# Layers 2 and 3 of a metaformer: feed-forward steps moved among the slots of the gathers, and GpSimd's roots at other places in its queue

## The chip, the cores and the metric

One NeuronCore of a Trainium2 chip runs the whole program in one launch. The metric is the device time of one execution in microseconds (us), as the median of repeated runs. The engines are TensorE (PE; its weight loads are PEld), VectorE (DVE), ScalarE (ACT), GpSimd (POOL) and SyncE (SP). Each works through its own queue of instructions in order, and they meet at semaphores.

## The reference, cut to what matters

The network has four layers on a tensor of 4 x 64 x 48 x 48; each adds a convolution-like mixing and then a feed-forward. The change touches the second half of layer 2 and of layer 3.

```python
# layer 2: deformable depthwise convolution (nine bilinear samples a pixel), then a mixture of eight experts
sampled = _bilinear_gather(xp, y, xc)
x = x + jnp.einsum('bckhw,ck->bchw', sampled, dw_w.reshape(C, K * K))
...
probs = jax.nn.softmax(ln(x) @ gate_w + gate_b)            # the two best experts of each token count
h = jax.nn.gelu(xf @ w1 + bb1, approximate=False);  out += we[:, None] * (h @ w2 + bb2)
# layer 3: deformable convolution (nine bilinear samples, masked, with a full 64 x 64 product each) ...
out = jnp.einsum('bgckhw,ogck->bohw', v * m[:, :, None], wg) + b[None, :, None, None]
# ... then a feed-forward of the best tokens: weights = ln(x) @ wr + br; top half of each image
h = jax.nn.gelu(ln(x) @ w1 + b1);  y = (h @ w2 + b2) * weights
processed + ln(x)
```

## The kernel before, in words

The 9216 tokens lie as 128 partitions x 72 slots of 64 channels in the tile X. Eight slots make a chunk; there are nine chunks (NCH = 9, CH = 8, S = 72).

**Gathering.** `Gather` (from L1896) serves both stages. For each slot GpSimd issues nine indirect DMAs (L1918), one for each sample point, each bringing four corner rows into one of four row buffers (NBUF = 4). Ahead of a slot GpSimd waits until its buffer was read (`read`, L1915). ScalarE stages a chunk's weights in PSUM (`stage`, L1926), and VectorE multiplies the rows with them (`weigh`, L1936).

**Layer-2 stage** (names l2f_..., `mixture_ffn` with `sampling`). TensorE sums the four corners of a slot (L1968); VectorE multiplies with the depthwise weights, reduces and adds to X (`finish`, L1979 to L1983). The sampling runs two chunks ahead of the feed-forward (AHEAD = 2): while chunk i is fed forward, slots of chunk i + 2 are sampled, one at each of the eight places k of `combine`. Ahead of that, at the start of the stage, slots 0 to 15 are sampled alone; VectorE then normalises chunk 0, and waits for its logits, their softmax and the choice of experts (`shift`, `gate`). At the head of chunk i VectorE runs the whole `norm` of chunk i + 1: mean, centred values, variance, a wait for GpSimd's root (the power -0.5, L934), scale, and a split into a high and a low part (L84, L1002). TensorE turns these parts at k = 1 and 2, and makes logits at k = 3 to 6; `shift` (L1015 to L1018) follows at k = 6 and `gate` (L1025 to L1038) behind the chunk. `down` at L1193 and L1195 are an expert's output products, `up` at L1185 and L1186 the hidden ones. The table of layer 3 is normalised alongside (`following`, L667 to L688).

**Layer-3 stage** (names l3g_..., `sample_and_feed`). VectorE weighs and reduces a slot (L1936, L1942). TensorE turns it (L2215), ScalarE copies it (L2260, L2261), TensorE makes the products with the taps (L2223), and VectorE adds them to X (`add`, L2329). PE, ACT and DVE run a hardware loop over the chunks. Behind the eight slots of a chunk, VectorE runs `norm`: a copy (L2309), the mean (L2310), the variance (to L2315), a wait for GpSimd's root (L2188), scale and split. Then TensorE turns the tokens (L2228), makes the router's logits (L2233), the hidden units (L2240) and the outputs (L2246, 32 matmul records in a chunk), all in one piece ahead of the next chunk's slots. The outputs of chunk c are stored during chunk c + 1 (L2297, L2302).

**GpSimd's order** is written out by hand. In layer 2: slots 0 to 16, root 0, slots 17 and 18, root 1, then eight slots and a root in turn. In layer 3: three slots, then eight slots and a root in turn, so that root c stands behind slot 8c + 10. A root that waits for VectorE holds up all gathers behind it.

After layer 3's stage, `select` finds the best tokens by a search on VectorE, and `store_tokens` writes the result.

Of the kernel before, what the change touches and what calls it, by code (L numbers as in the profile page):

```python
# [17 lines left out]
F32R = mybir.dt.float32r  # L18
# [6 lines left out]
P = 128  # L25
# [817 lines left out]
def mixture_ffn(nc, name, X, ident, rev_rank, A, layer, sampling_of=None, points_of=None, table_of=None):  # L843
# [7 lines left out]
    with Stage(nc, name) as st:  # L851
# [66 lines left out]
        def _(pool):  # L918
# [19 lines left out]
            if sampling:  # L938
                gather = sampling.gather
                gather.open(pool)  # L940
                gather.pool(pool, range(0, AHEAD * CH + 1))
                for c in range(NORM_AHEAD):
                    root(c)
                gather.pool(pool, range(AHEAD * CH + 1, AHEAD * CH + NBUF - 1))
                for i in range(sampled_chunks - 1):
                    root(i + 1)
                    gather.pool(pool, range((i + AHEAD) * CH + NBUF - 1, (i + AHEAD + 1) * CH + NBUF - 1))
                root(sampled_chunks)
                gather.pool(pool, range((NCH - 1) * CH + NBUF - 1, S))
            else:  # L950
                for c in range(NORM_AHEAD):
                    root(c)
# [12 lines left out]
        def _(dve):  # L965
# [75 lines left out]
            def combine(i, sample, last_chunk):  # L1041
# [8 lines left out]
                next_after = dict(zip((1, 4, 7), next_steps))  # L1050
                for k in range(CH):
# [10 lines left out]
                    if k == 6 and not last_chunk:  # L1062
                        shift(i + 1)
# [52 lines left out]
            def chunk(i, sample, last_chunk=False):  # L1116
# [24 lines left out]
        def _(pe):  # L1141
# [56 lines left out]
            TURN_LATE = 2 if NT_BUF == 1 else 1  # L1198
            HIDDEN_AT = (range(0, 2), range(2, 4), range(4, 6), range(6, 8)) if points else (range(0, 3), range(3, 6), range(6, 8), ())
            LOGITS_AT = {3: range(0, 2), 4: range(2, 4), 5: range(4, 6), 6: range(6, 8)}  # L1200

            def chunk(i, sample, last_chunk=False):

                for k in range(CH):
# [14 lines left out]
                    if k == 1:  # L1219
                        pe.wait_ge(s["logits_read"], i + 1)  # L1220
                        turn(i + 1, 0)
# [20 lines left out]
        def _(act):  # L1242
# [26 lines left out]
            def chunk(i, stage):  # L1269
# [3 lines left out]
                for e in range(E_N):  # L1273
# [3 lines left out]
                    if e == E_N // 2 - 1:  # L1277
# [738 lines left out]
def deformable_conv_and_selective_ffn(nc, X, xn, table, written, ident, A):  # L2016

    with Stage(nc, "l3") as keep:
# [108 lines left out]
        with Stage(nc, "l3f") as ffn:  # L2127
            y_late = ffn.sb("y", [P, CH + S, C])
            w_late = ffn.sb("w", [P, CH + S])
            y, w = y_late[:, CH:], w_late[:, CH:]  # L2130
            tables = {n: ffn.sb(n, shape, dt) for n, (shape, dt) in SEARCH_TABLES.items()}
            sample_and_feed(nc, X, ident, table, index, weight, taps_w, bias, xn, y_late, w_late, tables, A)
# [3 lines left out]
def sample_and_feed(nc, X, ident, table, index, weight, taps_w, bias, xn, y_late, w_late, tables, A):  # L2136
# [5 lines left out]
    with Stage(nc, "l3g") as st:  # L2142
# [14 lines left out]
        ps_t = [st.ps(f"turn{n}", [P, 2 * BANK]) for n in range(2)]  # L2157
# [3 lines left out]
        s = {n: st.sem(n) for n in ("w_read", "w_made", "load", "table", "biased", "split", "cleared", "turned", "copied", "made", "added", "const", "dve", "var", "rstd", "parts",  # L2161
# [20 lines left out]
        def _(pool):  # L2182
# [16 lines left out]
        def _(pe):  # L2199
            pe.sem_inc(s["made"], 2)  # L2200
            pe.sem_inc(s["tokens"], 1)
            pe.sem_inc(s["y"], 1)
            pe.sem_inc(s["w_made"], 1)
            pe.wait_ge(s["load"], LOADS)
            pe.wait_ge(s["split"], 3)
            pe.wait_ge(s["cleared"], 2)
            with pe.Fori(0, NCH) as i:
                for k in range(CH):
                    at = i * CH + k
                    v = g.sampled[k % 2][:].rearrange("p k c -> p (k c)")  # L2210
                    pe.wait_ge(g.read, at + 1 + NBUF)
                    pe.wait_ge(s["copied"], at + 1)
                    for m in range(NPAIR):
                        cols = slice(m * P, min((m + 1) * P, K2 * C))
# [315 lines left out]
```

## Time and profile before

| | us |
|---|---|
| median of 3 runs (3823.52 to 3824.07) | 3823.83 |
| the profiled execution | 3821.71 |
| its span, first to last instruction | 3819.8 |
| layer-2 stage: first gather issued, last gather issued | 1686.1, 2540.6 |
| layer-3 stage: first gather issued, last gather issued | 2830.6, 3666.8 |

All durations are from that one profiled execution. A row of a timeline gives start, duration, engine, line and operation, output and inputs, and in brackets how long the engine had stood idle and what released it. "issue" is idle time for which the profile shows no wait. Matmul rows are merged; a few matmul records can be missing. PEclk is TensorE's granted clock as a share of its 2.4 GHz; 0.50 is its other level, 1.2 GHz.

### The profile page before, as it was taken

How to read it: one execution, taken by the hardware profiler on the slowest of the kernel's cores; microseconds unless marked ns; L12 is line 12 of the kernel's file. 1: busy time of each engine (PE TensorE's matmuls, PEld its weight loads, DVE VectorE, ACT ScalarE, POOL GpSimd, SP SyncE). 2: the span in 40 equal slices, each digit the busy share in tenths (PEclk: the TensorE clock that was granted, in tenths of full speed). 3: DMA queues.
4: the chain of work that ended last, by engine and by line, in shares of the span. 5: the costliest groups of instructions: out<-in, count | busy, mean ns of one | idle time of the engine just before them, and what ended most of it. 6: DMA issues, size and time to landing. Idle time of an engine off the chain costs nothing. (4 is left out here: it accounts for less than half of the span.)

```text
span 3819.8 us, 35587 instructions
## 1 busy us (share of the span) xinstructions
PE 2427.2 (64%) x13568; PEld 1869.6 (49%) x13568; DVE 2332.8 (61%) x2895; ACT 809.5 (21%) x1347; POOL 1692.2 (44%) x1499
## 2 busy tenths in 40 slices
PE   2868996980666889925566666686922455444541
PEld 2757995980233579912344444465312344334441
DVE  5982887120799678844466666673054666666656
ACT  1241553002233145400111111112100111111110
POOL 2000002000788511127777777741027777777730
PEclk7986998995889989957788888886965555555555
DMA  1000000005000011123333343331013333333321
GB/s 28 1 1 10 1 1 11 1 10 62 8 0 0 1 37 34 42 73 105 94 100 108 108 118 108 108 87 28 0 54 105 100 102 102 102 102 101 102 57 25
DMA packets 129052, 213.77 MB, mean 56 GB/s; under 512 B 47102, under 2 KB 83350, under 8 KB 128135
## 3 DMA queue, kind: packets, MB, share of 16 engines
q0 software_dynamic: 62208, 169.95, 15.4%
q1 hardware_dynamic: 66695, 41.81, 5.1%
q8 instruction: 96, 1.57, 0.2%
q14 instruction: 53, 0.43, 0.0%
HBM read 184.97 MB, written 26.69 MB: 55 GB/s over the span
## 5 line engine op out<-in xcount | busy, mean ns | idle before, releaser
L1918 POOL DMA_INDIRECT l3g_rows<-l_table,l_index x648 | 627.4, 968 | 196.8 <-issue 195.3
L1918 POOL DMA_INDIRECT l2f_rows<-l_table,l_index x648 | 624.9, 964 | 201.2 <-issue 192.5
L1968 PE MATMUL l2f_ps_sampled<-l2f_rows,ident 128*128 128x512 f32 (+1 forms) x1152 | 378.5, 486 | 218.2 <-DVE l2f_rows L1936 152.1
L1648 POOL TENSOR_TENSOR l1w_point<-l1w_hat_x,l1w_hat_a 128x1296 f32<-128x1296 f32 x100 | 291.6, 2952 | 350.7 <-ACT l1w_hat_x L1609 233.9
L1968 PEld LDWEIGHTS l2f_ps_sampled<-l2f_rows,ident 128*128 128x128 f32 x1152 | 199.9, 209 | 396.8 <-DVE l2f_rows L1936 224.6
L1693 PE MATMUL l1w_ps_acc<-l1w_part,ident 128*128 128x384 f32 x600 | 230.2, 527 | 206.6 <-DVE l1w_part L1668 206.6
L1942 DVE TENSOR_REDUCE l3g_sampled<-l3g_rows 128x576 f32<-128x2304 f32 x72 | 293.3, 4074 | 2.5
L1693 PEld LDWEIGHTS l1w_ps_acc<-l1w_part,ident 128*128 128x128 f32 x600 | 113.2, 201 | 323.5 <-DVE l1w_part L1668 234.8
L1936 DVE TENSOR_TENSOR l2f_rows<-l2f_rows,l2f_ps_near_weight 128x2304 f32<-128x2304 f32 x72 | 183.4, 2547 | 108.5 <-DMA l2f_rows<-l_table,l_index 108.5
L2215 PE MATMUL l3g_ps_turn<-ident,l3g_sampled 128*128 128x128 f32 (+1 forms) x360 | 93.0, 422 | 225.8 <-DVE l3g_sampled L1942 225.8
L2223 PE MATMUL l3g_ps_out<-l_taps_w,l3g_sampled_t 128*128 128x64 f32 (+1 forms) x720 | 182.2, 424 | 61.2 <-ACT l3g_sampled_t L2261 61.2
L1936 DVE TENSOR_TENSOR l3g_rows<-l3g_rows,l3g_ps_near_weight 128x2304 f32<-128x2304 f32 x72 | 183.4, 2547 | 51.3 <-DMA l3g_rows<-l_table,l_index 51.3
L2223 PEld LDWEIGHTS l3g_ps_out<-l_taps_w,l3g_sampled_t 128*128 128x128 f32 (+1 forms) x720 | 160.5, 317 | 101.4 <-ACT l3g_sampled_t L2261 81.2
L1253 ACT ACTIVATE l2f_hidden<-l2f_ps_hidden,l2f_b_t 128x512 f32<-128x512 f32 x144 | 93.5, 685 | 452.5 <-PE l2f_ps_hidden L1186 452.2
L1668 DVE TENSOR_TENSOR l1w_part<-l1w_v_halo,l1w_ps_share 128x1152 f32<-128x1152 f32 x100 | 135.3, 1353 | 75.1 <-DMA l1w_v_halo<-v_image 71.4
L2215 PEld LDWEIGHTS l3g_ps_turn<-ident,l3g_sampled 128*128 128x128 f32 (+1 forms) x360 | 62.6, 208 | 237.0 <-DVE l3g_sampled L1942 164.1
L1195 PEld LDWEIGHTS l2f_ps_expert<-l2f_w,l2f_hidden 128*128 128x128 f32 x1152 | 153.6, 207 | 3.8
L1679 DVE TENSOR_REDUCE l1w_ps_share<-l1w_point 128x144 f32<-128x1296 f32 x100 | 150.3, 1503 | 0.0
L1195 PE MATMUL l2f_ps_expert<-l2f_w,l2f_hidden 128*128 128x64 f32 x1152 | 149.2, 287 | 0.0
L2228 PE MATMUL l3g_ps_turn<-ident,l3g_parts 128*128 128x128 f32 x72 | 17.7, 428 | 203.5 <-DVE l3g_parts L2321 203.5
L1195 PEld LDWEIGHTS l1f_ps_expert<-l1f_w,l1f_hidden 128*128 128x128 f32 x1152 | 139.7, 191 | 5.6
L1195 PEld LDWEIGHTS l0f_ps_expert<-l0f_w,l0f_hidden 128*128 128x128 f32 x1152 | 139.9, 192 | 3.8
(533 smaller groups left out, 5142.7 us busy)
## 6 DMA issues: line engine op xcount, KB each, us to landing
l2f_rows<-l_table,l_index POOLq DMA_INDIRECT x648, 2.8
l3g_rows<-l_table,l_index POOLq DMA_INDIRECT x648
l_table<-l2x_xp SPq DMA_DIRECT2D x24, 320.0 KB
l_table<-late_xn SPq DMA_DIRECT2D x24, 320.0 KB
l1w_v_halo<-v_image SPq DMA_DIRECT2D x16, 320.0 KB
l_table<-l1f_next_zeros SPq DMA_DIRECT2D x4, 648.0 KB
load_x_channels<-in_x SPq DMA_DIRECT2D x4, 576.0 KB
v_image<-l1a_v SPq DMA_DIRECT2D x16, 144.0 KB
```

The lines of the kernel that those rows point to most:

```text
L1195: mm = pe.matmul(ps_y[k % 2][:, e], hidden[:, e, k * P:(k + 1) * P], w2[:, e], start=False, stop=(e == E_N - 1))
L1253: act.activation(hidden[:, e, half * BANK:(half + 1) * BANK], ps_h[e % NH_BUF][:], ACT.Gelu, bias=b1_t[:, e:e + 1])\
L1648: pool.tensor_tensor(point[n % 2][:], hat_x[e][:], hat_a[(q * N + d) % 2][:], ALU.mult).then_inc(s["point"], 1)
L1668: dve.tensor_tensor(part[n % 2][:].rearrange("p (i m c) -> p i m c", i=QR, c=HD), v_h[:, q * QR + d:(q + 1) * QR + d, e * HEADS:(e + BX) * ...
L1679: dve.tensor_reduce(share[:, n % 2 * QS * HEADS:(n % 2 + 1) * QS * HEADS], point[n % 2][:].rearrange("p s (h k) -> p (s h) k", k=K2), AX, ...
L1693: mm = pe.matmul(acc[:, i, 0:BX * C], ident[:], part[n % 2][:, i * BX * C:(i + 1) * BX * C], start=(m == 0), stop=(m == NSTEP - 1))
L1918: pool.indirect_dma_start(out=self.rows[s % NBUF][:, k], out_offset=None, in_=self.table, in_offset=bass.IndirectOffsetOnAxis(ap=self.inde ...
L1936: dve.tensor_tensor(rows, rows, w.unsqueeze(2).to_broadcast([P, K2 * CORNERS, C]), ALU.mult).then_inc(self.weighed, 1)
L1942: return dve.tensor_reduce(self.sampled[n % 2][:], self.rows[n][:].rearrange("p k (r c) -> p k c r", c=C), AX, ALU.add)\
L1968: mm = pe.matmul(out, self.ident[:], self.gather.rows[n][:, points, q * C:(q + 1) * C], start=(q == 0), stop=(q == CORNERS - 1))
L2215: mm = pe.transpose(ps_t[k % 2][0:cols.stop - cols.start, m * P:(m + 1) * P], v[:, cols], ident[:])
L2223: mm = pe.matmul(ps_o[k % 2][:, 0:C], vt[k % 2][rows, m], taps_w[rows, m], start=(m == 0), stop=(m == NPAIR - 1))
```

## The change

Both stages are rearranged. In layer 2, GpSimd's order becomes: slots 0 to 17, root 0, root 1, slots 18 to 25, root 2 and so on, so that root i stands behind slot 8i + 9 from root 1 on. VectorE makes the statistics of chunk i + 1 at the head of chunk i as before, but scales and splits after k = 1; the turns move to k = 2 and 3, the logits to k = 4 to 6, the shift to k = 7, and ScalarE copies the first turned half after all eight hidden units of a half instead of after four.

In layer 3, the hardware loops become straight code. Root c moves to behind slot 8c + 9. The feed-forward of chunk i - 1 is spread over the slots of chunk i: statistics at k = 0, scale and split at k = 1, tokens at k = 2, logits and two hidden units at k = 3, two at k = 4, outputs at k = 5 to 7, stores at k = 4 and, a chunk later, k = 2. The copy ahead of the mean goes, two clears go, the turning banks become one for the slots and one for the feed-forward.

```diff
@@ mixture_ffn, GpSimd @@
-                gather.pool(pool, range(0, AHEAD * CH + 1))
-                for c in range(NORM_AHEAD):
-                    root(c)
-                gather.pool(pool, range(AHEAD * CH + 1, AHEAD * CH + NBUF - 1))
-                for i in range(sampled_chunks - 1):
-                    root(i + 1)
-                    gather.pool(pool, range((i + AHEAD) * CH + NBUF - 1, (i + AHEAD + 1) * CH + NBUF - 1))
-                root(sampled_chunks)
-                gather.pool(pool, range((NCH - 1) * CH + NBUF - 1, S))
+                gather.pool(pool, range(0, AHEAD * CH + 2))
+                root(0)
+                for i in range(1, sampled_chunks + 1):
+                    root(i)
+                    gather.pool(pool, range((i + AHEAD - 1) * CH + 2, min((i + AHEAD) * CH + 2, S)))
@@ combine @@
+                if sampling and not last_chunk:
+                    *stats, rescale, split_again = norm_steps(i + NORM_AHEAD, False)
+                    for step in stats:
+                        step()
+                    after = {1: lambda: (rescale(), split_again())}
-                    if k == 6 and not last_chunk:
+                    if k == (7 if sampling else 6) and not last_chunk:
                         shift(i + 1)
@@ chunk, VectorE @@
-                if sampling and not last_chunk:
-                    norm(i + NORM_AHEAD, False)
-                elif following:
+                if following and last_chunk:
                     follow(i - 1)
@@ mixture_ffn, TensorE @@
-            TURN_LATE = 2 if NT_BUF == 1 else 1
+            TURN_AT, TURN_LATE = (2, 3) if sampling else (1, 1)
-            LOGITS_AT = {3: range(0, 2), 4: range(2, 4), 5: range(4, 6), 6: range(6, 8)}
+            LOGITS_AT = {4: range(0, 2), 5: range(2, 5), 6: range(5, 8)} if sampling else \
+                {3: range(0, 2), 4: range(2, 4), 5: range(4, 6), 6: range(6, 8)}
@@ mixture_ffn, ScalarE @@
-                    if e == E_N // 2 - 1:
+                    if e == (E_N if sampling else E_N // 2) - 1:
@@ sample_and_feed, GpSimd @@
-            g.pool(pool, range(0, NBUF - 1))
             pool.wait_ge(s["const"], 1)
-            for i in range(NCH - 1):
-                g.pool(pool, range(i * CH + NBUF - 1, (i + 1) * CH + NBUF - 1))
-                root(i)
-            g.pool(pool, range((NCH - 1) * CH + NBUF - 1, S))
+            g.pool(pool, range(0, CH + 2))
+            for c in range(NCH - 1):
+                root(c)
+                g.pool(pool, range((c + 1) * CH + 2, min((c + 2) * CH + 2, S)))
             root(NCH - 1)
@@ sample_and_feed, TensorE (behind the taps of slot at = 8 i + k) @@
+                if i and k == 2:
+                    tokens(i - 1)
+                if i and k == 3:
+                    logits(i - 1, at)
+                    up(i - 1, (0, 1))
+                if i and k == 4:
+                    up(i - 1, (2, 3))
+                if i and k >= 5:
+                    down(i - 1, range(3 * (k - 5), min(3 * (k - 4), CH)))
+            tokens(NCH - 1)
+            logits(NCH - 1, S)
+            up(NCH - 1, range(UNITS))
+            down(NCH - 1, range(CH))
@@ sample_and_feed, VectorE @@
-            dve.memset(ps_y[:], 0.0).then_inc(s["cleared"], 1)
-            dve.memset(ps_w, 0.0).then_inc(s["cleared"], 1)
-                link(dve.tensor_scalar(square[:], x, 1.0, None, ALU.mult))
-                link(dve.tensor_reduce(total[:], square[:], AX, ALU.add))
+                link(dve.tensor_reduce(total[:], x, AX, ALU.add))
...
+            for at in range(S):
+                i, k = divmod(at, CH)
+                r, n = divmod(k, NBUF)
+                if at >= 2:
+                    dve.wait_ge(s["copied"], at - 1)
+                g.vector(dve, i * ROUNDS + r, n, k, i)
+                if at:
+                    add(at - 1)
+                if i and k == 0:
+                    stats(i - 1)
+                if i and k == 1:
+                    rescale(i - 1)
+                if i >= 2 and k == 2:
+                    store(i - 2)
+                if i and k == 4:
+                    store_w(i - 1)
+            add(S - 1)
+            stats(NCH - 1)
+            store(NCH - 2)
+            rescale(NCH - 1)
+            store_w(NCH - 1)
+            store(NCH - 1)
```

## Rows read from the trace of the kernel before

**Rows 1.** Groups of GpSimd: line, operation, count, busy, mean ns, idle before
```profile
L1918 POOL DMA_INDIRECT l3g_rows<-l_table,l_index x648 | 627.4, 968 | 196.8 <-issue 195.3 <-DVE l3g_sampled L1942 1.5
L1918 POOL DMA_INDIRECT l2f_rows<-l_table,l_index x648 | 624.9, 964 | 201.2 <-issue 192.5 <-PE l2f_ps_sampled L1968 7.7 <-POOLq L1911 0.9
```
**Rows 2.** Waits of layer 2's stage: waiter, releaser, total us, times, longest
```profile
DVE l2f_xn L994 <- POOL l2f_rstd L934: 111.2, 9, 16.3
...
POOL l2f_rows L1918 <- PE l2f_ps_sampled L1968: 7.7, 12, 1.3
```
**Rows 3.** Timeline, GpSimd: roots 0 and 1 of layer 2
```profile
1885.10 2.93 POOL L934 TENSOR_TENSOR l2f_rstd<-l2f_var,l2f_minus_half 128x16 f32<-128x16 f32 x1 [6.66 <-DVEq L990]
...
1911.32 2.94 POOL L934 TENSOR_TENSOR l2f_rstd<-l2f_var,l2f_minus_half 128x16 f32<-128x16 f32 x1
```
**Rows 4.** Timeline, VectorE: statistics of layer 2's chunk 0, end of chunk 1's
```profile
1881.69 0.69 DVE L976 TENSOR_REDUCE l2f_total<-X 128x8 f32<-128x512 f32 x1
...
1884.79 0.17 DVE L987 TENSOR_SCALAR l2f_var<-l2f_var 128x8 f32<-128x8 f32 x1
...
1905.72 0.17 DVE L987 TENSOR_SCALAR l2f_var<-l2f_var 128x8 f32<-128x8 f32 x1
```
**Rows 5.** Timeline, VectorE: end of layer 2's first chunk, to the next variance
```profile
1971.14 0.21 DVE L1015 TENSOR_TENSOR l2f_prob<-l2f_ps_turn,l2f_gate_b 128x64 f32<-128x64 f32 x1
...
1971.75 0.23 DVE L1018 TENSOR_TENSOR l2f_prob<-l2f_prob,l2f_top 128x64 f32<-128x64 f32 x1
1973.40 2.55 DVE L1936 TENSOR_TENSOR l2f_rows<-l2f_rows,l2f_ps_near_weight 128x2304 f32<-128x2304 f32 x1 [1.43 <-DMA l2f_rows<-l_table,l_index]
...
1992.68 0.19 DVE L684 TENSOR_SCALAR l2f_var<-l2f_var 128x8 f32<-128x8 f32 x1
```
**Rows 6.** Timeline, GpSimd and VectorE: gathers and slots of layer 3's first chunk
```profile
2856.63 0.95 POOL L1918 DMA_INDIRECT l3g_rows<-l_table,l_index  x1 [0.30 <-issue]
...
2859.48 2.55 DVE L1936 TENSOR_TENSOR l3g_rows<-l3g_rows,l3g_ps_near_weight 128x2304 f32<-128x2304 f32 x1 [4.40 <-DMA l3g_rows<-l_table,l_index]
...
2866.03 0.21 DVE L2329 TENSOR_TENSOR X<-X,l3g_ps_out 128x64 f32 x1
...
2938.64 0.22 DVE L2329 TENSOR_TENSOR X<-X,l3g_ps_out 128x64 f32 x1 [4.83 <-PE l3g_ps_out L2223]
2938.89 0.43 DVE L2309 TENSOR_SCALAR l3g_square<-X 128x512 f32 x1
...
2961.27 1.43 POOL L1918 DMA_INDIRECT l3g_rows<-l_table,l_index  x1 [0.18 <-issue]
```
**Rows 7.** Timeline, all engines: last two chunks of layer 3's stage
```profile
3624.44 7.09 PE L2246 MATMUL l3g_ps_y<-l3g_w,l3g_hidden 128*128 128x64 f32 x32 [0.78 <-ACT l3g_hidden L2272]
...
3666.77 0.95 POOL L1918 DMA_INDIRECT l3g_rows<-l_table,l_index  x1 [0.30 <-issue]
...
3670.46 2.54 DVE L1936 TENSOR_TENSOR l3g_rows<-l3g_rows,l3g_ps_near_weight 128x2304 f32<-128x2304 f32 x1
...
3701.12 3.79 PE L2246 MATMUL l3g_ps_y<-l3g_w,l3g_hidden 128*128 128x64 f32 x32 [0.82 <-ACT l3g_hidden L2272]
```
**Rows 8.** Stretches: us, busy us of PE, PEld, DVE, ACT, POOL, PEclk, DMA, GB/s
```profile
2570.00:2600.00 30.00, 22.65 (x165) 20.19 (x163) 19.30 (x40) 11.73 (x18) 0.00 (x0) 0.95 0.05 14
2600.00:2640.00 40.00, 32.55 (x131) 30.08 (x131) 17.49 (x24) 6.43 (x10) 3.36 (x2) 0.50 0.08 20
1686.00:2541.00 855.00, 569.37 (x2490) 367.81 (x2491) 513.14 (x645) 112.44 (x171) 647.84 (x656) 0.81 0.38 108
```
**Rows 9.** Timeline, TensorE: output products of a slot, layer 2's last two chunks
```profile
2588.39 1.89 PE L1195 MATMUL l2f_ps_expert<-l2f_w,l2f_hidden 128*128 128x64 f32 x16
...
2622.52 3.51 PE L1195 MATMUL l2f_ps_expert<-l2f_w,l2f_hidden 128*128 128x64 f32 x16
```
**Rows 10.** Timeline, VectorE and GpSimd: start of layer 3's stage
```profile
2830.47 4.95 DVE L2285 TENSOR_TENSOR X<-X,l_bias 128x4608 f32<-128x4608 f32 x1
...
2830.55 5.77 POOL L1918 DMA_INDIRECT l3g_rows<-l_table,l_index  x1 [0.66 <-issue]
```

More of the change, by code:

```diff
@@ L2156, in sample_and_feed @@
         hidden = st.sb("hidden", [P, NH, CT])
-        ps_t = [st.ps(f"turn{n}", [P, 2 * BANK]) for n in range(2)]
+        ps_t, ps_f = (st.ps(n, [P, 2 * BANK]) for n in ("turn", "feed"))
         ps_o = [st.ps(f"out{n}", [P, BANK]) for n in range(2)]
@@ L2275, in _, with tokens, gelu @@
-            with act.Fori(0, NCH - 1) as i:
-                chunk(i, True)
-            chunk(NCH - 1, False)
+            def tokens(c):
+                act.wait_ge(s["tokens"], c + 1)
+                act.activation(xt[:].bitcast(F32R), ps_f[:], ACT.Copy).then_inc(s["xt"], 1)
+            def gelu(c, units):
+                for u in units:
+                    m, half = divmod(u, 2)
+                    if u == 0 and c:
+                        act.wait_ge(s["y"], c)
+                    act.wait_ge(s["h"], c * UNITS + u + 1)
+                    act.activation(hidden[:, m, half * BANK:(half + 1) * BANK], ps_f[:, half * BANK:(half + 1) * BANK], ACT.Gelu_apprx_tanh,
+                                   bias=b1[:, m:m + 1]).then_inc(s["gelu"], 1)
@@ new lines, in _ @@
+            for at in range(S):
+                i, k = divmod(at, CH)
+                if k == CH - 1 and i + 1 < NCH:
+                    g.stage(act, i + 1)
+                act.wait_ge(s["turned"], at + 1)
+                if at >= 2:
+                    act.wait_ge(s["made"], at - 1)
+                act.activation(vt[at % 2][0:last, NPAIR - 1], ps_t[0:last, (NPAIR - 1) * P:NPAIR * P], ACT.Copy)
+                act.activation(vt[at % 2][:, 0:NPAIR - 1].rearrange("p m n -> p (m n)"), ps_t[:, 0:(NPAIR - 1) * P], ACT.Copy)\
+                   .then_inc(s["copied"], 1)
+                if i and k == 2:
+                    tokens(i - 1)
+                if i and k == 3:
+                    gelu(i - 1, (0, 1))
+                if i and k == 4:
+                    gelu(i - 1, (2, 3))
@@ L2344, in _, with add @@
-            store_w(NCH)
-            store(NCH)
+            def add(at):
+                xs = X[:, at]
+                dve.wait_ge(s["made"], at + 1)
+                dve.tensor_tensor(xs, xs, ps_o[at % 2][:, 0:C], ALU.add).then_inc(s["added"], 1)
+            for at in range(S):
+                i, k = divmod(at, CH)
+                r, n = divmod(k, NBUF)
+                if at >= 2:
+                    dve.wait_ge(s["copied"], at - 1)
+                g.vector(dve, i * ROUNDS + r, n, k, i)
+                if at:
+                    add(at - 1)
[5 more added lines that the diff above has]
+                    store(i - 2)
+                if i and k == 4:
+                    store_w(i - 1)
```

143 lines of the change are left out of this document (54 added, 89 removed).

## The prediction, as put on record before the changed kernel ran

> **What bounds the kernel now.** I read the groups by engine first, restricted to GpSimd. Each gathering stage has 648 indirect DMAs (72 slots of nine), and GpSimd spends nearly 630 us of either stage issuing them, with a further 195 us of "issue" idle between them [rows 1]. So a gather costs 0.95 us plus 0.30 us, 1.25 us in all, and a slot 11.25 us. The reader is to see that almost nothing else holds GpSimd up: in both stages the gathers are the bound, and time can only be won where GpSimd waits or behind the last gather. Next I read GpSimd's timeline for its waits, then VectorE's for what those waits are on. VectorE has the opposite look: in the layer-2 stage it stands 111.2 us in nine waits for GpSimd's root [rows 2], some 16 us in a chunk. That idle is what the eye falls on and what the change takes away, but VectorE has time to spare. The last views are the two tails, where the feed-forward alone remains.
>
> **Layer-2 stage, waits that go.** GpSimd stood 6.66 us ahead of root 0 [rows 3]; with slot 17 (11.25 us) put before that root, the wait is covered. Twelve gathers waited for TensorE to release a row buffer, 7.7 us in all [rows 2]; less the usual 0.30 us each, 12 x 0.30 = 3.6, that is 4.1 us. They come when VectorE starts a chunk three slots late, so I count them as gone. Gain 6.66 + 4.1 = 10.8 us, at worst 6.7 if the buffer waits stay.
>
> **Layer-2 stage, the wait that comes.** The new order is slots 0 to 17, root 0, root 1, slots 18 to 25, root 2 and so on. Between root 0 and root 1 nothing is left. Root 1 needs the variance of chunk 1, and VectorE makes that only after it has used root 0: scale and split, turn, logits, softmax, gate, then the statistics. In the trace root 0 ends at 1885.10 + 2.93 = 1888.03 [rows 3] and the variance of chunk 1 at 1905.72 + 0.17 = 1905.89 [rows 4], 17.86 us later; a variance takes 0.14 us to reach GpSimd (1884.96 [rows 4] to 1885.10 [rows 3]). Before, slots 17 and 18 filled that stretch and root 1 started at 1911.32 [rows 3] without waiting. Now GpSimd stands there for 17.9 + 0.1 = 18.0 us, and slots 18 to 71 are queued behind it. The chain is one of dependences, so nothing shortens it unless TensorE is faster there: bounds 15 and 18. The net so far is 18.0 - 10.8 = +7.2 us.
>
> **Layer-2 stage, the later roots.** Root 2 stands behind slot 25 instead of slot 26. VectorE starts the last slot of a chunk at 1973.40 and has the variance at 1992.68 + 0.19 = 1992.87 [rows 5], 19.47 us later. Moving the shift from slot 6 to slot 7 puts three instructions into that stretch, 1971.14 to 1971.98 [rows 5], 0.84 us, which were hidden by a DMA wait of 1.43 us [rows 5]. So 20.31 us, and 0.14 for the signal. GpSimd reaches the root two slots after the last gather of that slot, 22.5 + 0.95 us; VectorE starts 2.85 us behind a last gather (2856.63 to 2859.48 [rows 6]). That is 2.85 + 20.45 = 23.30 against 23.45: no wait, but 0.15 us of cover only. I take 0; were each of the six late by 0.5, it would be 3 us.
>
> **Layer-2 stage, the tail.** Behind the last gather two chunks of feed-forward are left. The moved shift lies on the path there twice, before each of the last two gates: 2 x 0.84 = +1.7 us. The rest (the variance earlier, the split after slot 1) does not shorten it, since TensorE's products bound it. Layer 2 in all: 7.2 + 1.7 = +8.9 us.
>
> **Layer-3 stage.** Root c moves ahead by a slot, behind slot 8c + 9, and the statistics are made after slot 8c + 8 is weighed and reduced. From the last gather G of slot 8c + 8: VectorE starts 2.85 us later and reaches the add 6.55 us after that (2859.48 to 2866.03 [rows 6]); from the add to the reduction is 0.25 us, with the copy (0.43 us) now gone (2938.64 to 2938.89 [rows 6]); the six statistics take 3.27 us in straight code (1881.69 to 1884.96 [rows 4]); 0.14 for the signal. Sum G + 13.06. GpSimd is at the root at G + 11.25 + 0.95 = G + 12.20. So each of eight roots waits 0.86 us, where none waited. A part is not new: a gather beside VectorE's normalisation takes 1.43 instead of 0.95 us [rows 6], and where the statistics delay a gather today that 0.48 falls into the wait tomorrow. I take 0.38 x 8 = +3.0 us, between 0 and 8 x 0.86 = 6.9. The scale and split no longer hold VectorE for a root, which gains nothing as slots come every 11.25 us. In the tail VectorE began the last slot at 3670.46, while the last gather was issued at 3666.77 [rows 7], so 3666.77 + 2.85 = 3669.62 was possible: 0.84 us of backlog go, and the copy with its gap, 0.46 us. The store of chunk 7 moves into the tail but fits into the wait for the last root. Tail -1.3 us, and layer 3 in all +1.7 us. TensorE's clock can add to it: the 32 output products of a chunk took 3.79 us in the tail and 7.09 us in the chunk before it [rows 7], so 3.3 us if the tail falls to the lower clock.
>
> **The sum.** 8.9 + 1.7 = +10.6 us on the profiled execution: 3821.7 + 10.6 = 3832.3. The median of the runs, 3823.8, lies 2.1 us above that execution, so the forecast for the median is 3834.4 us. About 0.2% (7.6 us) is what a measurement of this kernel can tell from no change.
>
> **Rivals.** (1) *Not slower, by the clock of the last chunk in layer 2.* From 2570 to 2600 us the granted clock is 0.95, from 2600 to 2640 us 0.50, that is the lower level of 1.2 GHz [rows 8]; 16 products of a slot take 1.89 us in the first and 3.51 us in the second [rows 9]. In the second stretch TensorE works 32.6 of 40 us without its clock rising. If it rises here, from the third slot on, 6 x (3.51 - 1.89) = 9.7 us go: +0.9 us, 3824.7. It decides at the third slot of the last chunk. For it: only the phase differs. Against: before the change the same work, behind the same wait, left the clock down. The repeats agree within 0.6 us, so the phase is fixed in one kernel but not across two.
> (2) *GpSimd and VectorE collide more.* The first gather of layer 3 took 5.77 us while an add with two SBUF operands ran for 4.95 us [rows 10]: VectorE holds gathers up. If the gather behind each root stays at 1.43 and the scale, now two slots later, hits another, 0.48 x 15 roots = 7.2 us come on top: 3841.6. The Trainium skill says in "SBUF — State Buffer", Who interferes with whom, that a VectorE instruction with two SBUF inputs contends with a GpSimd instruction that reads SBUF; the first gather agrees with that, and it would speak for this case, as the number of such collisions is not reduced.
> (3) *TensorE becomes the bound of layer 2.* In 855 us it is busy 569 us at a clock of 0.81 [rows 8]. The dense stretches that follow VectorE's waits are spread out by the change. If TensorE then stays at 0.50 throughout, its work takes 569 x 0.81 / 0.50 = 922 us: +67 us, near 3900. Against it: at that clock it would have no gaps left. The Trainium skill ("TensorE: Matmul & The Clock Gate", Loop structure matters more than you think) says that waits between matmuls let the clock drop; by that rule this case would be the likely one, and the granted 0.81 in a stage full of waits bears it out in part only.
> (4) *Faster: the new waits are hidden.* If the chain between the first two roots runs ahead of GpSimd after all, and every later root finds its variance ready, the 18.0 and the 3.0 us drop out: 10.6 - 21.0 = -10.4, 3813.4. It decides at root 1 of layer 2. For it speaks only that no root there waited before, save the first; against it, that two slots of gathers stood between the first two roots, and now none.
>
> **How the numbers follow.** Forecast 0.53, rival 1 0.20, rival 2 0.15, rival 3 0.04, rival 4 0.08. The likeliest gives 3834.4. Its bounds reach from 10.6 - 3.0 (no layer-3 waits) - 3.0 (shorter chain) = +4.6 up to +10.6 + 4.1 + 3.0 + 3.9 + 3.3 if all went badly. The range takes in rival 1 without the layer-3 waits (0.9 - 3.0 = -2.1, 3821.7, and 3820 with some of the shorter chain) and rival 2 with the slow tail (3841.6 + 3.3): 3820 to 3845. Slower by over 0.2%, above 3831.5: most of the forecast (0.44), rivals 2 and 3 (0.19), 0.63. Within 0.2%: the lower part of the forecast (0.09), rival 1 (0.20) and a half-hidden rival 4 (0.01), 0.30. Faster: the rest of rival 4, 0.07.
>
> **What would show it.** In the changed profile: a wait of about 18 us on GpSimd between the first two roots of layer 2, and none ahead of the first; buffer waits near zero; VectorE's waits for roots gone, with as much DMA wait in their place; in layer 3 roots that wait 0.4 to 0.9 us each, and a gathering stretch 3 us longer. The forecast is wrong if the first two roots of layer 2 stand less than 10 us apart, if the last chunk of layer 2 runs at 2.4 GHz, or if gathers no longer follow each other at 1.25 us.

## The result, and the profile after

| | us |
|---|---|
| kernel before, median of 18 runs | 3824.1 (3822.8 to 3829.2) |
| changed kernel, median of 18 runs | 3817.5 (3811.0 to 3821.1) |
| ratio, 95% interval | 0.9981 [0.9975, 0.9987] |
| profiled execution, before and after | 3821.7, 3817.9 |
| its span, before and after | 3819.8, 3815.9 |

The change makes the kernel some 7 us (0.19%) faster. The forecast was 10.6 us slower, and the time lies below its range. I cut both spans at GpSimd's rows: from the first gather of a stage to the end of its last, the tail of layer 2 from there to GpSimd's first memset of the next stage (2541.68 to 2645.91 after), and what lies behind the last gather of layer 3.

| us | before | after | difference | forecast |
|---|---|---|---|---|
| up to layer 2's first gather (code unchanged) | 1686.1 | 1683.2 | -2.9 | 0 |
| layer 2, gathering | 855.5 | 858.5 | +3.0 | +7.2 |
| layer 2, tail | 111.4 | 104.2 | -7.2 | +1.7 |
| between the stages | 177.6 | 177.6 | 0 | 0 |
| layer 3, gathering | 837.2 | 838.9 | +1.7 | +3.0 |
| behind layer 3's last gather | 152.1 | 153.6 | +1.5 | -1.3 |

The first row is chance: in the fifteen traces of this study it lies between 1683.2 and 1687.3 with the same code. The rest follows from a few views. First, the groups of GpSimd, as in [rows 1] (busy, mean ns, idle before):

```profile
L1918 POOL DMA_INDIRECT l3g_rows<-l_table,l_index x648 | 623.0, 961 | 197.0 <-issue 196.3
L1918 POOL DMA_INDIRECT l2f_rows<-l_table,l_index x648 | 620.5, 958 | 197.3 <-issue 190.2
```

The gathers themselves have become shorter by 4.4 us in either stage (624.9 and 627.4 before). Next the waits of layer 2's stage, as in [rows 2]:

```profile
DVE l2f_rows L1936 <- DMA l2f_rows<-l_table,l_index: 271.0, 57, 8.6
...
POOL l2f_rstd L934 <- DVEq L986: 18.0, 1, 18.0
...
DVE l2f_xn L990 <- POOL l2f_rstd L934: 8.5, 1, 8.5
...
POOL l2f_rows L1918 <- PE l2f_ps_sampled L1968: 6.1, 20, 0.3
```

VectorE's 111.2 us of waits for roots are one of 8.5. They have moved into its waits for the DMA, which were 108.5 us before and are 271.0 now; its waits for TensorE's sums of a slot, 89.0 us before and 27.9 now, went the same way. No wait for a row buffer is longer than the usual 0.3 us. In the gathering GpSimd has one long wait, root 1's, of 18 us. Its timeline shows it, and the kind of wait that layer 3 has at its roots:

```profile
1886.71 2.94 POOL L934 TENSOR_TENSOR l2f_rstd<-l2f_var,l2f_minus_half 128x16 f32<-128x16 f32 x1
1907.65 2.90 POOL L934 TENSOR_TENSOR l2f_rstd<-l2f_var,l2f_minus_half 128x16 f32<-128x16 f32 x1 [18.00 <-DVEq L986]
...
2941.78 1.67 POOL L2186 TENSOR_TENSOR l3g_rstd<-l3g_var,l3g_minus_half 128x8 f32<-128x8 f32 x1 [0.83 <-DVEq L2336]
```

So GpSimd's new waits are there as forecast. The gain is in the tail of layer 2. The same two stretches as in [rows 8], and TensorE's output products of the last chunk and of layer 3's tail, as in [rows 9] and [rows 7]:

```profile
2570.00:2600.00 30.00, 26.05 (x168) 23.19 (x166) 15.72 (x31) 9.98 (x15) 0.00 (x0) 0.89 0.10 27
2600.00:2640.00 40.00, 21.20 (x131) 19.26 (x131) 21.52 (x34) 7.83 (x11) 5.79 (x2) 0.67 0.15 39
```
```profile
2605.42 0.79 PE L1184 MATMUL l2f_ps_hidden<-l2f_xt,l2f_w_high 128*128 128x512 f32 x1 [8.75 <-ACT l2f_hidden L1253]
...
2606.87 3.51 PE L1194 MATMUL l2f_ps_expert<-l2f_w,l2f_hidden 128*128 128x64 f32 x16
...
2613.56 2.05 PE L1194 MATMUL l2f_ps_expert<-l2f_w,l2f_hidden 128*128 128x64 f32 x16
...
2616.67 1.89 PE L1194 MATMUL l2f_ps_expert<-l2f_w,l2f_hidden 128*128 128x64 f32 x16
...
3694.39 7.09 PE L2232 MATMUL l3g_ps_y<-l3g_w,l3g_hidden 128*128 128x64 f32 x32 [0.78 <-ACT l3g_hidden L2284]
```

TensorE stands idle behind the first slot of layer 2's last chunk (8.75 us here, 7.87 before). It starts again at 1.2 GHz as before, but from the chunk's third slot on the granted clock is 2.4 GHz: 131 matmul records take 21.20 us of TensorE in place of 32.55 [rows 8]. That is rival 1. Layer 3's tail stands at 1.2 GHz this time (7.09 us for 32 products, 3.79 in [rows 7]).

### The profile page after: what moved, and what is told of

Same layout as the page of the kernel before. It is cut to its first block and busy times, and to the rows that moved or that the text cites. A ratio compares the mean times of both kernels' runs of the same rounds, so it can differ in the third digit from the quotient of the medians.

```text
span 3815.9 us, 34908 instructions
## 1 busy us (share of the span) xinstructions
PE 2492.4 (65%) x13568; PEld 1904.4 (50%) x13568; DVE 2328.2 (61%) x2882; ACT 791.7 (21%) x1332; POOL 1682.9 (44%) x1499
## 5 line engine op out<-in xcount | busy, mean ns | idle before, releaser
L1918 POOL DMA_INDIRECT l2f_rows<-l_table,l_index x648 | 620.5, 958 | 197.3 <-issue 190.2
L1968 PE MATMUL l2f_ps_sampled<-l2f_rows,ident 128*128 128x512 f32 (+1 forms) x1152 | 418.9, 524 | 180.0 <-DVEq L1980 147.0
L1968 PEld LDWEIGHTS l2f_ps_sampled<-l2f_rows,ident 128*128 128x128 f32 x1152 | 215.8, 223 | 387.6 <-issue 197.4
L1936 DVE TENSOR_TENSOR l2f_rows<-l2f_rows,l2f_ps_near_weight 128x2304 f32<-128x2304 f32 x72 | 183.8, 2553 | 272.5 <-DMA l2f_rows<-l_table,l_index 271.0
L1194 PEld LDWEIGHTS l2f_ps_expert<-l2f_w,l2f_hidden 128*128 128x128 f32 x1152 | 145.4, 198 | 3.7
L2294 ACT ACTIVATE l3g_sampled_t<-l3g_ps_turn 64x128 f32<-64x128 f32 x72 | 19.5, 271 | 594.3 <-PE l3g_ps_turn L2244 594.3
L1194 PE MATMUL l2f_ps_expert<-l2f_w,l2f_hidden 128*128 128x64 f32 x1152 | 141.3, 278 | 0.0
```

The source lines that it names most:

```text
L1194: mm = pe.matmul(ps_y[k % 2][:, e], hidden[:, e, k * P:(k + 1) * P], w2[:, e], start=False, stop=(e == E_N - 1))
L1918: pool.indirect_dma_start(out=self.rows[s % NBUF][:, k], out_offset=None, in_=self.table, in_offset=bass.IndirectOffsetOnAxis(ap=self.inde ...
L1936: dve.tensor_tensor(rows, rows, w.unsqueeze(2).to_broadcast([P, K2 * CORNERS, C]), ALU.mult).then_inc(self.weighed, 1)
L1968: mm = pe.matmul(out, self.ident[:], self.gather.rows[n][:, points, q * C:(q + 1) * C], start=(q == 0), stop=(q == CORNERS - 1))
```

## The experiments

Theory from these views: root 1's wait costs its 18 us and is repaid twice, by TensorE's clock in one chunk and by gathers that meet VectorE less. Rivals: the wait is hidden; layer 3 makes the gain; the clock is chance from run to run. Stage times are from each profile, cut as above; "32 products" is the last such row of layer 3's tail.

| kernel | median | ratio to before [95%] | layer 2 gathering | its tail | layer 3 gathering | behind it | 32 products |
|---|---|---|---|---|---|---|---|
| 1 two slots between roots 0 and 1 | 3799.7 | 0.9946 [0.9932, 0.9959] | 842.2 | 101.2 | 836.5 | 153.1 | 7.09 |
| 2 layer 3's roots later | 3807.9 | 0.9965 [0.9953, 0.9978] | 857.5 | 102.2 | 832.8 | 153.2 | 7.09 |
| 3 both | 3791.6 | 0.9920 [0.9907, 0.9934] | 842.0 | 101.2 | 831.1 | 151.3 | 4.76 |
| 4 layer 2's change alone | 3814.4 | 0.9984 [0.9975, 0.9993] | 857.5 | 102.2 | 837.7 | 152.4 | 5.24 |
| 5 layer 3's change alone | 3817.9 | 0.9994 [0.9985, 1.0003] | 852.6 | 111.2 | 836.6 | 153.5 | 7.09 |
| 6 new order, old feed-forward in layer 2 | 3818.0 | 0.9996 [0.9985, 1.0007] | 860.8 | 103.0 | 840.8 | 151.5 | 4.64 |
| 7 before, shift late in each chunk | 3810.1 | 0.9972 [0.9961, 0.9982] | 852.0 | 101.6 | 837.9 | 151.3 | 3.79 |
| 8 after, last shift early | 3814.7 | 0.9981 [0.9973, 0.9990] | 856.3 | 103.9 | 838.9 | 153.6 | 7.09 |
| 9 before, last shift late | 3810.7 | 0.9978 [0.9969, 0.9987] | 854.3 | 101.2 | 836.9 | 152.9 | 4.96 |
| 10 before again (one execution) | 3821.8 | - | 854.6 | 111.3 | 837.8 | 155.3 | 7.09 |
| 11 before, with a pause | 3810.1 | 0.9978 [0.9969, 0.9987] | 852.6 | 100.7 | 836.9 | 151.9 | 3.79 |
| 12 after, scale at once | 3817.2 | 1.0003 [0.9990, 1.0017] | 858.1 | 101.9 | 839.1 | 153.8 | 7.09 |
| 13 before, two slots between roots, last shift late | 3813.0 | 0.9984 [0.9975, 0.9993] | 855.3 | 100.9 | 837.6 | 155.5 | 7.09 |

The kernel before was measured again beside each group of these runs, with medians from 3818.2 to 3821.5, so kernels of different groups are compared by their ratios. Line numbers shift by a few from kernel to kernel.

**1 to 3: the waits are on the path.** Runs 1 and 2 have one edit each, run 3 both:

```diff
                 root(0)
+                gather.pool(pool, range(AHEAD * CH + 2, AHEAD * CH + 4))   # slots 18, 19
                 for i in range(1, sampled_chunks + 1):
                     root(i)
-                    gather.pool(pool, range((i + AHEAD - 1) * CH + 2, min((i + AHEAD) * CH + 2, S)))
+                    gather.pool(pool, range((i + AHEAD - 1) * CH + (4 if i == 1 else 2), min((i + AHEAD) * CH + 2, S)))
@@ layer 3, each root but the last @@
+                late = range((c + 1) * CH + 2, min((c + 1) * CH + 3, S))
+                g.pool(pool, late, range(2))          # two gathers of the next slot
                 root(c)
+                g.pool(pool, late, range(2, K2))      # its other seven, then the slots as before
```

> The changed kernel, with the gathers of slots 18 and 19 put between root 0 and root 1 of layer 2; all else as changed. Theory (the 18.00 us that GpSimd waits for root 1 are on the path, and were paid back elsewhere): the wait goes, VectorE starts the chunk with more slots landed, so some 4 us of row-buffer waits come back as in the kernel before; 3817.5 - 18 + 4 = about 3803, and the first to last gather of layer 2 takes about 844 us in place of 858.5. Rival (the wait is hidden: GpSimd would stand later in any case, behind row buffers): 3816 to 3819. Rival of the clock (the tail of layer 2 gains its 7 us only by phase): the gathering falls as said, but the last chunk shows 3.51 us for 16 output products of a slot in place of 1.89, and the time is about 3811.

> The changed kernel, with each of the eight roots of layer 3 that stand between gathers put behind the second gather of the next slot; layer 2 as changed. Theory (each of these roots waits 0.83 to 0.87 us for the variance, and two gathers of 1.25 us cover that): the eight waits go, 8 x 0.85 = 6.8 us less, and the time is about 3811; VectorE reaches the rescale some 10 us after the slot's last gather, the root ends some 5 us after it, so nothing is late by it. Rival (a gather that falls beside VectorE's statistics is held up by as much as the wait was, as 1.43-us gathers stood behind the roots in the kernel before: 8 x 0.48 = 3.8 us come back): about 3815. Rival (the end of layer 3 is set by VectorE, not by GpSimd): 3817 to 3818.

> Both edits: two slots between the first two roots of layer 2, and layer 3's roots behind the second gather of the next slot. Theory: the gains add, about 3803 - 6.8 = 3797. If the wait for root 1 is hidden: about 3811. If layer 3's waits only change places: about 3803.

GpSimd's timeline in run 1, roots 0 and 1 and the next wait for a row buffer:

```profile
1890.07 2.93 POOL L934 TENSOR_TENSOR l2f_rstd<-l2f_var,l2f_minus_half 128x16 f32<-128x16 f32 x1
...
1916.31 2.94 POOL L934 TENSOR_TENSOR l2f_rstd<-l2f_var,l2f_minus_half 128x16 f32<-128x16 f32 x1
...
1920.55 1.02 POOL L1919 DMA_INDIRECT l2f_rows<-l_table,l_index  x1 [1.30 <-PE l2f_ps_sampled L1969]
```

The wait of 18.00 us is gone, one buffer wait of 1.30 us is what comes back, and the gathering is 842.2 us in place of 858.5, as the theory has it. In run 2 no root between gathers waits, and layer 3 gathers in 832.8 us in place of 838.9. In run 3 the two add up: by the ratio 0.8% or some 30 us below the kernel before, the fastest of all. In the gathering GpSimd's waits for roots count nearly in full (16.3 us less for the 18.00, 6.1 for the 6.1 of layer 3); by the ratios run 1 is some 13 us and run 2 some 6 us below the changed kernel. The rival of hidden waits falls.

**4 and 5: which stage.** Each has one stage as changed and the other as before.

> Layer 2's stage as changed, layer 3's stage as before the change. Theory (the traces put layer 3's gathering at +1.7 us and its tail at +1.5 us, the latter by the lower clock): 3817.5 - 3 = about 3814.5, or 3816 if the tail's clock is by chance. Rival (the gain is made in layer 3, and layer 2 costs the 9 us that were forecast): about 3833, that is 9 above the kernel before. Layer 2's last chunk at 1.89 us per 16 output products if the new arrangement sets its clock.

> Layer 3's stage as changed, layer 2's as before the change: the other half of the split. Theory (layer 2 gave about 6 us, layer 3 costs 1 to 3): 1 to 3 us above the kernel before of the same call; each of seven or eight roots of layer 3 waits 0.84 us; the gathering of layer 3 takes about 838.5 us against 837.2. In layer 2's tail the 16 output products of a slot take 3.51 us throughout the last chunk, as in the trace of before, if the arrangement sets the clock; if it is a matter of chance from run to run, they may take 1.89. Rival (layer 3 gains): 3 us or more below the kernel before.

Layer 2's change alone has nearly the whole gain (0.9984). Layer 3's interval takes in no change, so the 2.3 us that its ratio gives as a gain (I expected a loss of 1 to 3) are not told apart from nothing; its gathering is 836.6 us, where I expected 838.5. Its roots wait as expected (0.84 to 0.89 us in five, 0.24 or 0.25 in three). In its trace layer 2's last chunk stayed at 3.51 us throughout, with the old arrangement, in a second program.

**6: the order without the spread.** Layer 3 as changed; in layer 2 only GpSimd's new order, with the old normalisation, shift, turns and copy.

> The changed kernel with GpSimd's new order in layer 2, but with layer 2's old feed-forward (all eight steps of the normalisation ahead of a chunk, shift at slot 6, turns at slots 1 and 2); layer 3 as changed. Theory (the old steps make VectorE wait for each root and let the scale collide with the gathers behind it, and leave the last chunk at 1.2 GHz): the 18 us wait at root 1 stays, the collisions of before come back (some 4 us), the tail is 7 to 9 us longer: 3817.5 + 11 to 13 = about 3829. Rival (the order of GpSimd alone makes the gain, the spread does nothing): 3816 to 3819. Rival of the clock by chance: 3822.

The 18 us are there, the gathering is 2 to 5 us longer than with the spread, as expected (the gathers alone take 622.9 us, 620.5 in the changed kernel's trace); but the tail is 103.0 us, at 1.89 us from the fourth slot on, and the time 3818. My theory that the spread raised the clock falls: with the new order of GpSimd alone it rises too.

**7 to 9 and 11: what sets the clock of one chunk.** Run 7 is the kernel before with one line of the change, run 9 the same for the last chunk alone, run 8 the changed kernel with this line undone for the last chunk alone, run 11 the kernel before with no instruction moved, but four small ones added:

```diff
-                    if k == 6 and not last_chunk:
+                    if k == (7 if sampling else 6) and not last_chunk:                     # run 7
+                    if k == (7 if sampling and i + 2 == NCH else 6) and not last_chunk:    # run 9
                         shift(i + 1)
@@ run 11 @@
                 if not last_chunk:
+                    if sampling and i + 2 == NCH:
+                        pause = chain(dve, s["pause"])
+                        for _ in range(4):
+                            pause(dve.memset(rest[:], 0.0))       # a chained write of a scratch tile
                     gate(i + 1)
```

> The kernel before, with one edit: in layer 2 the shift of the next chunk's logits behind slot 7 in place of slot 6. The idle time of TensorE ahead of the last chunk was 7.87 us in the trace of before and 8.75 us in that of after, and the last chunk's instructions are the same in both. Theory A (this small delay alone sets where the clock rises): the tail falls from 111.4 to about 103 us, 16 output products take 1.89 us from the third slot on, and the time is 6 to 8 us below the kernel before. Theory B (the spread of chunk 7's products sets it): the tail is 1.7 us longer than before, at 3.51 us, and the time 1 to 2 us above. A shift that meets a wait in every chunk hardly counts, as VectorE has idle time.

> The changed kernel with the shift of the last chunk's logits alone back behind slot 6; all else as changed. Theory A (the small delay ahead of the last chunk sets its clock): TensorE's idle time there falls by about 0.8 us to some 7.9, the last chunk stays at 3.51 us for 16 products, and the time is 6 to 9 us above the changed kernel, about 3825. Theory B (the spread sets it): 1.89 us from the third slot on, and the tail about 0.8 us shorter, 3816.5.

> The kernel before, with the shift moved from slot 6 to slot 7 for the last chunk's logits alone: three instructions of 0.84 us together change place, once. Theory (a delay of under 1 us ahead of the last chunk decides whether TensorE's clock rises in it): the tail of layer 2 falls from 111 to about 102 us, 1.89 us for 16 output products from the third slot on, and the time to about 3811, as with the shift moved in every chunk (3810.06). Rival (moving it in every chunk is needed, as the dense stretches of chunk 7 must come at other times): 3.51 us throughout, and 1 us above the kernel before.

> The kernel before, with four small VectorE instructions that write a scratch tile put ahead of the last chunk's gate: no instruction changes place, the last chunk only starts some 0.7 to 0.9 us later. Theory (only when TensorE starts again after its clock has fallen counts, not which work was moved): the tail falls to about 102 us at 1.89 us from the third slot on, and the time to about 3811. Rival (the place of the shift counts): 3.51 us throughout, the tail 0.8 us longer, and the time that of the kernel before plus 0.8.

**10: the kernel before again.**

> The kernel before, unchanged, for a second look at its trace. Theory (the arrangement, and not chance, leaves the last chunk of layer 2 at 1.2 GHz): all eight slots of the last chunk at 3.51 us, the tail 111 us, as in its first trace and in the one with only layer 3 changed. Rival (chance from run to run): 1.89 us from the third or fourth slot on, the tail 102 to 104 us. Layer 2's gathering, 855.5 and 852.6 us in the two traces of this code, is expected between them.

The pair 10 and 11 shows it best. TensorE's timeline in run 10, and beneath it the stretch of its last chunk (columns as in [rows 8]):

```profile
2597.24 0.79 PE L1185 MATMUL l2f_ps_hidden<-l2f_xt,l2f_w_high 128*128 128x512 f32 x1 [7.86 <-ACT l2f_hidden L1253]
...
2610.92 3.51 PE L1195 MATMUL l2f_ps_expert<-l2f_w,l2f_hidden 128*128 128x64 f32 x16
...
2614.76 3.51 PE L1195 MATMUL l2f_ps_expert<-l2f_w,l2f_hidden 128*128 128x64 f32 x16
```
```profile
2598.00:2630.00 32.00, 31.79 (x131) 29.41 (x129) 12.84 (x16) 4.13 (x6) 1.09 (x1) 0.50 0.09 25
```

and in run 11, with the pause itself on VectorE, and the same stretch:

```profile
2588.88 0.69 DVE L1129 MEMSET l2f_rest<- 128x64 f32 x4
```
```profile
2598.03 0.79 PE L1189 MATMUL l2f_ps_hidden<-l2f_xt,l2f_w_high 128*128 128x512 f32 x1 [8.64 <-ACT l2f_hidden L1257]
...
2606.17 2.24 PE L1199 MATMUL l2f_ps_expert<-l2f_w,l2f_hidden 128*128 128x64 f32 x16
...
2609.47 1.89 PE L1199 MATMUL l2f_ps_expert<-l2f_w,l2f_hidden 128*128 128x64 f32 x16
```
```profile
2598.00:2630.00 32.00, 21.40 (x131) 19.46 (x131) 18.19 (x24) 5.20 (x8) 4.78 (x2) 0.71 0.10 27
```

In run 11 TensorE starts again 0.79 us later than in run 10, after 8.64 us of idle time in place of 7.86, with the same products in the same order. In run 10 the clock stays at 0.50 through the chunk's other seven slots although TensorE is busy 31.79 of 32 us; in run 11 it rises from the third slot on. A pause that does nothing makes the kernel before 0.22% [0.13, 0.31] faster, as much as the whole change does. Moving the shift does the same, in each chunk (run 7) or in the last alone (run 9). So it is not the moved instruction that matters: a delay of under 1 us is enough.

Run 8 limits that. Its idle time is back at 7.87 us, and yet the clock rises:

```profile
2606.53 0.79 PE L1184 MATMUL l2f_ps_hidden<-l2f_xt,l2f_w_high 128*128 128x512 f32 x1 [7.87 <-ACT l2f_hidden L1253]
...
2618.22 1.89 PE L1194 MATMUL l2f_ps_expert<-l2f_w,l2f_hidden 128*128 128x64 f32 x16
```

So the idle time is not the cause by itself; theory A as I put it for that run falls. Layer 2 in the old arrangement stayed at 1.2 GHz in all three traces (before, 5, 10); all twelve traces of another arrangement came up to 2.4 GHz, eleven from the third slot and run 6 from the fourth. So far as fifteen traces tell, it goes with the arrangement and not with chance from run to run. (Single executions of the kernel before without a trace go down to 3807.6 us, 11 us below the median beside them, so the clock may rise there at times; no trace shows it.) What decides in the chip is left open. In the three traces TensorE started again 3.8 to 4.0 us after the granted clock had fallen, in the eleven 4.3 to 5.2 us, in run 6 3.2 us, read from stretches of 1 us.

**12: the scale put back.**

```diff
                     for step in stats:
                         step()
-                    after = {1: lambda: (rescale(), split_again())}
+                    rescale()
+                    split_again()
+                    after = {}
```

> The changed kernel, with the scale and the split of layer 2's normalisation put back straight behind the root, ahead of the chunk, in place of behind slot 1; turns, shift and GpSimd's order as changed. It prices this one part. Theory (the scale collided with the gather behind the root; moving it behind a slot took some 4 us of longer gathers away): the durations of layer 2's gathers above 0.948 us sum to 9 to 11 us in place of 5 to 6, the gathering is 3 to 5 us longer than 857.5 us, and the time is about 3821. Rival (the fall of that sum comes from elsewhere, and VectorE's waits for roots cost nothing): 5 to 6 us, and 3817.

The gathers' durations above 0.948 us sum to 7.1 us (6.7 in the changed kernel's trace, 11.5 in that of before), and the gathering is 858.1 us: my theory falls, the rival is nearer. The gathers behind seven roots take 1.4 us again, but VectorE's statistics lengthen five gathers only, twelve in the trace of run 10. VectorE waits 32.7 us for roots, where the changed kernel has 8.5, and the gathering is as long. The time doesn't decide here (its runs reach from 3814 to 3839 us); the readings are the trace's.

**13: two slots between the roots, without the spread.** Layer 3 as before; layer 2 with the order of run 1, the old feed-forward, and the late last shift of run 9.

> The kernel before with two edits in layer 2 only: GpSimd's order is slots 0 to 17, root 0, slots 18 and 19, root 1, slots 20 to 25, root 2 and so on, and the shift of the last chunk's logits alone goes behind slot 7. The feed-forward is not spread: all eight steps of the normalisation stay ahead of each chunk. Theory (the order of GpSimd and the clock of one chunk are the whole gain; VectorE's waits for roots cost nothing): root 0 no longer waits (6.7 us less), the row-buffer waits lose their 4 us, layer 2's gathering takes 843 to 846 us against 854, its tail 102 us, and the time is about 3800, the same as with the spread (3799.7). Rival (the spread is what keeps the gathers at their pace): the gathering takes 850 us or more and the time is 3806 or more, while VectorE waits some 100 us for roots as before.

GpSimd's timeline, root 1 and the gather behind it (slot 20), and between them VectorE's start on slot 16; beneath, the same start in run 1:

```profile
1913.66 2.94 POOL L934 TENSOR_TENSOR l2f_rstd<-l2f_var,l2f_minus_half 128x16 f32<-128x16 f32 x1
...
1918.43 2.55 DVE L1933 TENSOR_TENSOR l2f_rows<-l2f_rows,l2f_ps_near_weight 128x2304 f32<-128x2304 f32 x1
...
1928.30 1.02 POOL L1915 DMA_INDIRECT l2f_rows<-l_table,l_index  x1 [11.69 <-PE l2f_ps_sampled L1965]
```
```profile
1911.09 2.55 DVE L1937 TENSOR_TENSOR l2f_rows<-l2f_rows,l2f_ps_near_weight 128x2304 f32<-128x2304 f32 x1 [0.22 <-DVE l2f_var L984]
```

The rival holds in the gathering and the time (VectorE waits 48.7 us for roots, though, not some 100): neither root waits, but most of the wait has only changed its name. In the old feed-forward VectorE finishes the normalisation of chunk 1, root included, before it weighs slot 16, and slot 20 needs slot 16's buffer. With the spread (run 1) it weighs slot 16 ahead of that root. The gathering takes 855.3 us, against 842.2 with the spread; 10.4 us of the 13.1 are this wait (11.69 against 1.30), the rest is in gathers that take 623.9 us against 621.2. This is what the spread is worth in the gathering: 2 to 5 us in the changed kernel, where the two roots stand back to back (run 6), and 13 us as soon as two slots stand between them.

## Why the prediction was wrong, step by step

**Waits that go: right.** Root 0 starts without a wait (1886.71), and the twelve long buffer waits are gone.

**The wait that comes: right**, 18.0 forecast, 18.00 measured, and the later roots of layer 2 don't wait (root 2 starts at 2000.99 with no idle time before it). These three terms gave +7.2 us. The time between the gathers of layer 2, roots included, grew from 230.6 to 238.0 us (855.5 - 624.9 and 858.5 - 620.5), +7.4.

**Missed: gathers of unchanged length in layer 2.** There the sum counted instructions and waits only; layer 3's had 0.48 us a root, 3.8 us, for shorter gathers. The gathers' own time fell by 4.4 us in either stage. So layer 2 grew by 3.0 us instead of 7.2. Rival 2 had this term with the wrong sign: it let the gathers behind the roots stay long and the scale hit others besides. But 24 gathers took over 1.1 us in layer 2 before and 13 after, in layer 3 17 and 2. In layer 2 none behind a root is long any more, the statistics lengthen one gather of a chunk where it was mostly two, and the scale lengthens five in all. Run 10, the kernel before again, shows two sorts of such collisions, GpSimd and VectorE:

```profile
1984.51 1.24 POOL L1918 DMA_INDIRECT l2f_rows<-l_table,l_index  x1 [0.30 <-issue]
1986.06 1.24 POOL L1918 DMA_INDIRECT l2f_rows<-l_table,l_index  x1 [0.30 <-issue]
...
2005.55 1.43 POOL L1918 DMA_INDIRECT l2f_rows<-l_table,l_index  x1 [0.19 <-issue]
```
```profile
1984.23 0.69 DVE L672 TENSOR_TENSOR late_xn<-X,l2f_next_total 128x512 f32<-128x512 f32 x1
...
1985.78 0.69 DVE L980 TENSOR_TENSOR l2f_xn<-X,l2f_total 128x512 f32<-128x512 f32 x1
1986.51 0.69 DVE L983 TENSOR_TENSOR l2f_square<-l2f_xn 128x512 f32<-128x512 f32 x1
...
2005.39 0.69 DVE L994 TENSOR_TENSOR l2f_xn<-l2f_xn,l2f_rstd 128x512 f32<-128x512 f32 x1 [16.33 <-POOL l2f_rstd L934]
2006.12 0.69 DVE L688 TENSOR_TENSOR late_xn<-late_xn,l2f_rstd 128x512 f32<-128x512 f32 x1
```

In each the gather starts beside a VectorE instruction with two SBUF operands. The Trainium skill ("SBUF — State Buffer", Who interferes with whom) says that such an instruction contends with a GpSimd instruction that reads SBUF; these rows agree. Where I used this to price rival 2, I took it that the number of collisions could not fall. Run 12 shows that moving the scale alone isn't what lowers the total: put back, it lengthens the gathers behind seven roots, and the total hardly grows. Which of the other moves lowers it was not separated.

**Missed: the tail of layer 2, the main step.** Behind the first gather of layer 2 the table's rows sum to -1.0 us, where the forecast was +10.6; of these 11.6 us, 8.9 are this term and 4.2 layer 2's gathering. I put the moved shift at 2 x 0.84 = +1.7 us. It is worth -9.8 us by itself (run 7: 101.6 against 111.4), since with 0.8 us of delay the clock rises in the last chunk. The changed kernel's tail is 7.2 us shorter. Rival 1 was this mechanism and was given 0.20; its place (the third slot) was right, and its price, 9.7 us less the 1.7, is near the 7.2. What misled was the argument against it, that the same work behind the same wait had left the clock down: run 11 shows that the same work a fraction of a microsecond later does not. And its time, 3824.7, took the 7.2 us of the gathering in full.

**Rival 3 did not come.** TensorE's granted clock over layer 2's gathering is 0.82 (0.81 in [rows 8]). The Trainium skill ("TensorE: Matmul & The Clock Gate", Loop structure matters more than you think) says that waits between matmuls let the clock drop. By that rule a longer wait should not have helped the tail; here a longer wait was followed by the higher clock (run 11), and 32 us with hardly a gap stayed at the lower one (run 10), so the measurement decides.

**Rival 4's** condition failed (root 1 waits), so that the measured time came nearer to its 3813.4 than to the forecast is luck.

**Layer 3: waits right, the sum small.** Seven of eight roots wait 0.83 to 0.87 us (0.86 forecast), one 0.24, 6.1 us in all where 6.9 were put; the gathers are 4.4 us shorter where 3.8 were put, and the stretch grew by 1.7 us against 3.0 forecast. **Its tail** was put at -1.3 us and measured +1.5: the granted clock there was the lower one. That had been named (3.3 us). It changes from trace to trace with the same code: the tail of the unchanged layer 3 shows 3.79, 4.96, 5.24 and 7.09 us for the 32 products in the runs 4, 7, 9 to 11 and 13. It was 7.09 us in two of seven traces of the old layer 3 and in six of eight of the changed one; whether the arrangement makes the lower clock likelier is not shown. At 7.09 us in both, the time behind the last gather is 155.3 and 155.5 us with the old layer 3 and 153.1 to 153.8 with the changed one, so the -1.3 us was about right at one clock.

**What stays open.** The two traces differ by 3.9 us, of which 2.9 lie ahead of the change; the executions differ by 5.0 to 9.6 us (the interval). Over the traces with each arrangement (for layer 2's gathering the runs with only a late shift or the pause, 7, 9 and 11, count as old, and run 8 as new), layer 2's gathering is 853.6 us with the old (six traces) and 857.4 with the new (four), the tail 111.3 (three) and 103.2, layer 3's gathering 837.4 (seven) and 838.5 (six): 3.8 - 8.1 + 1.1 = -3.2 us. Two to six microseconds of the measured gain are not accounted for.

## What to carry to other kernels

Price a wait in full on the engine that bounds the stage, and look at what a change puts between two dependent roots: two slots of gathers there turned a gain of 0.2% into 0.5%, though only because the feed-forward had been taken out from between first. Before a small gain is put down to the code that was moved, look at the granted clock of every short stretch, and run the old kernel with a pause that does nothing in the same place. A tail of TensorE that sits at 1.2 GHz is a case to try a delay on, since 0.7 us of nothing took 10 us off the tail here.

## What the runs showed of the hardware that I had not expected

TensorE's granted clock stayed at 1.2 GHz through 32 us in which the engine was busy 31.79 us, and came up in the same chunk when TensorE started again 0.79 us later. Layer 2's unchanged code gave the same answer in three traces, while in layer 3's tail the clock differed from run to run. And how often gathers and VectorE's instructions meet is worth some 4 us in a stage of 648 gathers, as much as the twelve waits for row buffers (4.1 us).
